# Local attention and low-rank stage: residual on TensorE, softmax in PSUM, head sums and GpSimd work in another order

**Profile.** How to read it: one execution, slowest core, us unless ns; L and a number is a source line. 1 busy time by engine, 2 the same in 40 slices (tenths; PEclk the granted TensorE clock), 3 DMA queues, 4 the chain that set the end, 5 groups by cost and what they waited for, 6 DMA issues and landing times. The chain is left out here.

```text
span 1119.2 us, 13710 instructions
## 1 busy us (share of the span) xinstructions
PE 1022.1 (91%) x4696; PEld 736.3 (66%) x4696; DVE 723.4 (65%) x1108; ACT 426.1 (38%) x1225; POOL 546.5 (49%) x389
## 2 busy tenths in 40 slices
PE   5688888787877999999999999999999978999998
PEld 1333333345646777777777777777777746888787
DVE  4899998885775777677776777765565544222223
ACT  3233332214112544545445554554444533212121
POOL 3566665545634775667657677673342002122121
PEclk9899998868888999999999999999999998999999
DMA  8000000001221333433334434431010006120001
GB/s 270 1 0 1 1 1 1 1 0 43 66 71 44 120 118 98 140 112 119 103 96 140 141 125 151 154 100 48 29 39 1 1 1 192 42 57 15 1 0 76
DMA packets 60964, 75.93 MB, mean 68 GB/s; under 512 B 8444, under 2 KB 44068, under 8 KB 60888
## 3 DMA queue, kind: packets, MB, share of 16 engines
q1 hardware_dynamic: 56032, 57.66, 16.2%
q0 software_dynamic: 4144, 17.04, 5.1%
q10 hardware_dynamic: 720, 0.36, 0.1%
HBM read 64.37 MB, written 10.68 MB: 67 GB/s over the span
## 5 line engine op out<-in xcount | busy, mean ns | idle before, releaser
L1359 POOL TENSOR_TENSOR shared<-shared 128x512 f32<-128x512 f32 x64 | 83.3, 1301 | 147.8 <-DVE shared L1510 147.4
L1431 ACT ACTIVATE c_xn<-c_xn,c_mn 128x64 f32<-128x64 f32 x256 | 85.9, 337 | 107.5 <-DVE c_mn L1524 107.5
L761 PE MATMUL ps<-woh,oh 128*128 128x512 f32 x256 | 103.7, 405 | 4.7 <-DVE ol L1536 4.7
L761 PE MATMUL ps<-xh,wqh 128*128 128x512 f32 x256 | 107.0, 418 | 0.0
L1508 DVE TENSOR_TENSOR shared<-ps,cs 128x512 f32<-128x512 f32 x80 | 55.1, 689 | 73.3 <-PE ps L763 73.3
L375 POOL TENSOR_TENSOR r<-r 128x1024 f32<-128x1024 f32 x32 | 77.1, 2408 | 50.7 <-DVE r L547 50.6
L763 PE MATMUL ps<-woh,ol 128*128 128x512 f32 x256 | 101.4, 396 | 0.0
L763 PE MATMUL ps<-xh,wql 128*128 128x512 f32 x256 | 101.1, 395 | 0.0
L762 PE MATMUL ps<-wol,oh 128*128 128x512 f32 x256 | 101.1, 395 | 0.0
L762 PE MATMUL ps<-xl,wqh 128*128 128x512 f32 x256 | 100.6, 393 | 0.0
L547 DVE TENSOR_TENSOR r<-ps,vpad 128x512 f32<-128x512 f32 x128 | 79.4, 684 | 22.4 <-PE ps L636 22.4
(11 more groups left out here) (177 smaller groups left out, 2436.4 us busy)
## 6 DMA issues: line engine op xcount, KB each, us to landing
stage<-in_wq SPq DMA_DIRECT2D x16, 512.0 KB, 4.2
stage<-in_wo SPq DMA_DIRECT2D x16, 512.0 KB, 3.9
w_wide<-dq SPq DMA_DIRECT2D x32, 172.0 KB, 2.8
wf<-w_wide SPq DMA_DIRECT2D x20, 256.0 KB, 3.1
qraw<-in_gate_qweight SPq DMA_DIRECT2D x16, 172.0 KB
qraw<-in_up_qweight SPq DMA_DIRECT2D x16, 172.0 KB
qraw<-in_down_qweight SPq DMA_DIRECT2D x10, 256.0 KB
w_down<-dq SPq DMA_DIRECT2D x10, 256.0 KB, 2.6
```

Source lines behind the costliest of these rows:

```text
L761: pe.matmul(dst, lh, rh, start=(first and c == 0), stop=False)
L1359: pool.tensor_tensor(qT[:, h * TPH:(h + 1) * TPH, :, p - 1, :], turn(ra), turn(rb), ALU.add)\
L1431: act.activation(part, part, ACT.Exp, scale=-1.0, bias=mn[:, c % 2, u:u + 1], accum_out=sm[:, c % 2, u:u + 1]).then_inc(exp_ready, 1)
```

**Old kernel.**

| what | value |
|---|---|
| median time | 1121.2 us |
| profiled execution: its time, its span | 1120.97 us, 1119.2 us |
| busy over the span: PE, DVE, ACT, POOL | 1022.1, 723.4, 426.1, 546.5 us |
| stretch 117.7 to 145.3 us, one tile of the local attention: PE, DVE, ACT, POOL busy | 22.94, 25.30, 8.60, 16.90 of 27.60 us; clock 0.94 |
| addition of the projection to x (L501), start to start of two tiles | 119.92 to 147.48 us |
| exponential (L448) and copy of a turned half (L431) in that stretch | 1.06 us, 1.02 us |
| stretch 276 to 300 us of the low-rank stage: PE, DVE, ACT, POOL busy | 20.00, 18.26, 5.50, 15.41 of 24.00 us |
| VectorE's repeats of the comparison of L1099, from 288.50 us on | 0.28 us each |
| GpSimd's eight bias additions (L1022) | 272.19 us, 10.05 us long |
| GpSimd's low halves of wk and wq (L217) behind them | 1.30 us and 2.43 us, from 282.20 us |
| last tile of the local attention added to x, start | 252.18 us |

**Task.**

```python
x = x + jnp.tanh(g_xattn[0]) * _L0_xattn_ref(_layernorm(x), ctx_4096, Wq, bq, Wk, bk, Wv, bv, Wo, bo)
x = x + jnp.tanh(g_ffn[0]) * _L0_ffn_ref(_layernorm(x), W_base, b_base, W_router, lora_A, lora_B)
...
def _L0_xattn_ref(x, cond, ...):            # 16 x 64 channels x 512 steps, 8 heads of 8, window 16
    q, k, v = Wq x + bq, Wk cond + bk, Wv cond + bv
    dots = jnp.einsum('bhdt,bhdtw->bhtw', qh, k_win) * scale
    attn = jax.nn.softmax(dots, axis=-1)    # over the 16 steps of the window
    out = jnp.einsum('bhtw,bhdtw->bhdt', attn, v_win)
    return Wo out + bo
...
def _L0_ffn_ref(x, W_base, b_base, W_router, lora_A, lora_B):   # 1024 tokens, 512 wide, 8 experts of rank 16
    topk_p, topk_i = jax.lax.top_k(softmax(xf @ W_router.T), 2)  # w: the two chances, to sum 1
    h = jnp.einsum('td,erd->ter', xf, lora_A)
    lora_out = jnp.einsum('ter,eor,te->to', h, lora_B, w) * 2.0
    return x @ W_base.T + b_base + lora_out
```

**Modification.** In the local attention the output weight is scaled by the gate once (`wo_gated`), the identity times x is the first matmul of the projection's group, and ScalarE writes the sum with the bias from PSUM to x. The shifted scores and their exponentials stay in PSUM (`T_win`, `T2`); the normalised ones go to SBUF. On TensorE one head sum stays ahead of the spread windows, and the others stand behind windows 3, 7 and 9 (before: two ahead, others behind 5 and 7); the second half is turned back behind window 2. VectorE's row statistics and normalisation of tile s+2 move ahead of the `r` products. In the low-rank stage GpSimd's low halves of wk and wq move ahead of that of W_base; its bias additions stand in one loop with the context's low halves and wait for the first `wx`. ScalarE's work is reordered to match.

```diff
@@ -234,6 +234,7 @@
         bias = sb("bias", [P, 4])
         gbo = sb("gbo", [P, 1])
+        wo_gated = sb("wo_gated", [P, P])
         graw = sb("graw", [P, 4])
         sel = sb("sel", [P, 2, 32])
@@ -266,7 +267,6 @@
         rstd_ready = sem("rstd_ready")
         xn_ready = sem("xn_ready")
-        xb_ready = sem("xb_ready")
         q_done = sem("q_done")
         q_ready = sem("q_ready")
@@ -300,7 +300,7 @@
         PARTS = WIN // GW
         PART_LAST = PARTS - 1
-        HEADS_AT = {5: 0, 7: 1}
+        HEADS_AT = {3: (0, 1), 7: (1, 0), 9: (1, 1)}
         def products(eng, qv, i, part):
@@ -411,11 +411,10 @@
                 act.activation(QB, QB, ACT.Identity, bias=bias[:, 0:1]).then_inc(q_ready, 1)
-            def biased(i):
-
-                act.wait_ge(xn_ready, i + 1)
-                act.wait_ge(gate_ready, 2)
-                act.activation(x[:, i, :], x[:, i, :], ACT.Identity, bias=gbo[:, 0:1]).then_inc(xb_ready, 1)
+            def output_out(i):
+
+                act.wait_ge(out_done, i + 1)
+                act.activation(x[:, i, :], M, ACT.Identity, bias=gbo[:, 0:1]).then_inc(x_ready, 1)
             def high_half(i, h):
@@ -441,15 +440,19 @@
             act.wait_ge(tables_landed, 48)
             act.activation(spread[:, :, :], spread_f[:, :, :], ACT.Copy).then_inc(spread_ready, 1)
-            for s in range(NT + 1):
+            act.wait_ge(w4_landed, 16)
+            act.activation(wo_gated[:, :], w4[:, 3, :], ACT.Copy, scale=gate[:, 0:1]).then_inc(gate_ready, 1)
+            for s in range(NT + 2):
                 i = s - 1
-                if s >= 1:
+                if 1 <= s <= NT:
                     act.wait_ge(shifted, s)
-                    act.activation(att[:, :, :, :], att[:, :, :, :], ACT.Exp, scale=float(LHD) ** -0.5)\
+                    act.activation(T2, T2, ACT.Exp, scale=float(LHD) ** -0.5)\
                        .then_inc(exp_ready, 1)
+                if s >= 2:
+                    output_out(s - 2)
                 if s + 1 < NT:
                     keys_values(s + 1)
-                if s >= 1:
+                if 1 <= s <= NT:
                     act.wait_ge(att_ready, s)
                     high_half(i, 0)
@@ -460,7 +463,6 @@
                     if s + 1 < NT:
                         queries(s + 1)
-                    biased(s)
@@ -494,11 +496,8 @@
                 products(dve, QB, i, part).then_inc(prod_ready, 1)
-            def add_output(i):
-
-                dve.wait_ge(out_done, i + 1)
-                dve.wait_ge(xb_ready, i + 1)
-                dve.scalar_tensor_tensor(x[:, i, :], M, gate[:, 0:1], x[:, i, :], ALU.mult, ALU.add).then_inc(x_ready, 1)
+            def next_sums(i):
+
                 dve.wait_ge(x_ready, i + 1)
                 row_sums(dve, g, st, i)
@@ -512,31 +511,33 @@
                     dve.wait_ge(fwd_done, s)
                     link(dve.tensor_reduce(mx[:, :, :], T_win.rearrange("p b w h -> p b h w"), AX.X, ALU.max))
-                    if s >= 2:
-                        dve.wait_ge(lo_ready, 2 * i)
-                    dve.tensor_tensor(att[:, :, :, :], T_win, mx[:, :, :].unsqueeze(2).broadcast_to([P, D // P, WIN, BH]),
+                    dve.tensor_tensor(T_win, T_win, mx[:, :, :].unsqueeze(2).broadcast_to([P, D // P, WIN, BH]),
                                       ALU.subtract).then_inc(shifted, 1)
                 if s < NT:
...
                 if 1 <= s <= NT:
                     dve.wait_ge(exp_ready, s)
-                    link(dve.tensor_reduce(sm[:, :, :], att[:, :, :, :].rearrange("p b w h -> p b h w"), AX.X, ALU.add))
+                    link(dve.tensor_reduce(sm[:, :, :], T_win.rearrange("p b w h -> p b h w"), AX.X, ALU.add))
                     link(dve.reciprocal(rs[:, :, :], sm[:, :, :]))
-                    dve.tensor_tensor(att[:, :, :, :], att[:, :, :, :],
+                    if s >= 2:
+                        dve.wait_ge(lo_ready, 2 * i)
+                    dve.tensor_tensor(att[:, :, :, :], T_win,
                                       rs[:, :, :].unsqueeze(2).broadcast_to([P, D // P, WIN, BH]), ALU.mult)\
                        .then_inc(att_ready, 1)
                 if s < NT:
                     part_of_products(s, 1)
+                if s + 2 < NT:
+                    statistics(s + 2)
                 if s == NT + 1:
                     row_indices(dve, g, link)
                 if s >= 2:
-                    add_output(s - 2)
+                    next_sums(s - 2)
                 if s == NT:
                     unpack_zeros(dve, g, link)
...
                     part_of_products(s, 2)
                 if s + 2 < NT:
-                    statistics(s + 2)
+                    normalise(s + 2)
                 if 1 <= s <= NT:
                     for n, w in enumerate(ORDER):
@@ -546,8 +547,6 @@
                         dve.tensor_tensor(r[:, w, :], RING[(2 + n) % 3], vpad[:, i % 3, w:w + D], ALU.mult)\
                            .then_inc(r_ready, 1)
-                if s + 2 < NT:
-                    normalise(s + 2)
             row_variances(dve, g, st)
@@ -594,10 +593,13 @@
                 if i >= 1:
                     pe.wait_ge(x_ready, i)
+                else:
+                    pe.wait_ge(gate_ready, 3)
+                pe.matmul(M, ident[:, :], x[:, i, :], start=True, stop=False)
                 for pair in range(WIN // 4):
                     pe.wait_ge(rsum_ready, 4 * i + pair + 1)
                     for w in (2 * pair, 2 * pair + 1):
-                        last = pe.matmul(M, w4[:, 3, :], r2[:, w, :], start=(w == 0), stop=(w == WIN // 2 - 1))
+                        last = pe.matmul(M, wo_gated[:, :], r2[:, w, :], start=False, stop=(w == WIN // 2 - 1))
                 last.then_inc(out_done, 1)
@@ -649,14 +651,14 @@
                     if s < NT:
                         reduce_heads(s, 0, 0)
-                        reduce_heads(s, 0, 1)
-                    turn_back(i, 1)
                     if i == 0:
                         pe.wait_ge(spread_ready, 1)
                     for n in range(WIN):
                         spread_window(i, n)
+                        if n == 2:
+                            turn_back(i, 1)
                         if s < NT and n in HEADS_AT:
-                            reduce_heads(s, 1, HEADS_AT[n])
+                            reduce_heads(s, *HEADS_AT[n])
                         if n == 11 and s + 1 < NT:
                             queries(s + 1)
@@ -1005,8 +1007,8 @@
                 if u == C_RING - 1:
                     store_tables()
-            load_piece(sp, a, g, 0, 0, Q23)
-            load_piece(sp, a, g, 0, 0, WV)
+                    load_piece(sp, a, g, 0, 0, Q23)
+                    load_piece(sp, a, g, 0, 0, WV)
             load_piece(sp, a, g, 0, 0, O01)
@@ -1014,30 +1016,39 @@
             pool.wait_ge(wh_ready, 1)
             pool.tensor_tensor(lal[:, :, :], la_raw[:, :, :], lah[:, :, :].bitcast(F32), ALU.subtract).then_inc(wl_ready, 1)
+            low_piece(pool, g, 0, 0, WK)
+            low_piece(pool, g, 0, 0, Q01)
             pool.wait_ge(wh_ready, 2)
             pool.tensor_tensor(wbl[:, :, :], wb_raw[:, :, :], wbh[:, :, :].bitcast(F32), ALU.subtract).then_inc(wl_ready, 1)
-            pool.wait_ge(gb_ready, 1)
-            for i in range(NT):
+
+            def bias_added(i):
                 pool.wait_ge(n["xn_ready"], i + 1)
                 pool.tensor_tensor(x[:, i, :], x[:, i, :], gb[:, :], ALU.add).then_inc(xb_ready, 1)
-            def scale_of_rows(i):
-                pool.wait_ge(var_ready, i + 1)
-                pool.tensor_tensor(g["rstd"][:, i:i + 1], g["veps"][:, i:i + 1], g["mhalf"][:, i:i + 1], ALU.pow)\
-                    .then_inc(rstd_ready, 1)
-
-            low_piece(pool, g, 0, 0, WK)
-            low_piece(pool, g, 0, 0, Q01)
-            for u in range(DC * NHALF):
+            def low_context(u):
                 c, h = u % DC, u // DC
                 t = slice(h * HALF, (h + 1) * HALF)
...
                 pool.tensor_tensor(cl[:, c, t], c_raw[:, u % C_RING, :], ch[:, c, t].bitcast(F32), ALU.subtract)\
                     .then_inc(cl_ready, 1)
-                if u % 2 == 1:
-                    scale_of_rows(u // 2)
+
+            def scale_of_rows(i):
+                pool.wait_ge(var_ready, i + 1)
+                pool.tensor_tensor(g["rstd"][:, i:i + 1], g["veps"][:, i:i + 1], g["mhalf"][:, i:i + 1], ALU.pow)\
+                    .then_inc(rstd_ready, 1)
+
+            low_context(0)
+            low_context(1)
+            pool.wait_ge(gb_ready, 1)
+            pool.wait_ge(wx_ready, 1)
+            bias_added(0)
+            bias_added(1)
+            for i in range(2, NT):
+                low_context(i)
+                bias_added(i)
+                if i - 2 < EARLY:
+                    scale_of_rows(i - 2)
             low_piece(pool, g, 0, 0, Q23)
-            scale_of_rows(EARLY - 1)
             low_piece(pool, g, 0, 0, WV)
```

(23 more changed lines are left out.)

**Predicted.** The prediction took VectorE to bound a local-attention tile. From 1121.2 us it subtracted 8 us for the local attention and 3 us for the low-rank stage, giving 1110 us, range 1102 to 1117.

**Outcome.** New time over old: 0.984, so faster.

The changed kernel takes 1103.6 us (median of 4 executions, 1102.7 to 1104.5) where the kernel before takes 1121.4 us (median of 4 as well): a ratio of 0.984, with a 95% interval of 0.9823 to 0.9857, or 17.8 us less. Its profiled execution took 1103.6 us with a span of 1101.8 us, 17.4 us less than the span before.

A forecast was written before the change was run, and what follows sets the result against it.

The forecast's parts named there:

- 8 us were expected of the local attention: Local attention: 2.5 us a tile off the path, part coming back as stalls; net 1.1 us over seven and a half tiles.
- 3 of the low-rank stage: Low-rank stage: 3 us won, with stretched VectorE operations and TensorE's 3.6 us wait gone, normalisations perhaps 1 to 2 us longer.
- VectorE bounds a tile: Local attention: VectorE is busy 25.30 of a tile's 27.60 us, the rest mostly waits for spread windows.
- its relief lies on the path: Local attention: residual addition (0.74 us), faster window sum (0.66) and wait before the first r product (1.09) give 2.5 us a tile.
- this delay: Local attention: the identity matmul adds two 0.43 us passes to the projection, delaying keys, values and the attention's split behind it.
- 0.6 to 1.5 us a tile of new stalls among the spread windows: Local attention: head sums, a turning back, a query matmul and transposes among windows fed through three banks stall a tile 0.6 to 1.5 us.
- the wait for wx: Low-rank stage: with GpSimd waiting for wx, stretched VectorE operations go and TensorE loses its wait of 3.6 us.
- the normalisations: Low-rank stage: low halves of wk and wq fall among the row normalisations and may stretch them by 1 to 2 us.
- the expert loop itself keeps its pace: Low-rank stage: the expert loop was expected to run at its old pace, with no gain or loss counted.
- The stated reason: Low-rank stage: one tiny VectorE operation took 4.96 us while GpSimd worked, repeats 0.28; holding GpSimd for wx should end the stretching.

**Why the total came out in the range, and the reasons in part did not.**

The forecast was 1110 us with a range of 1102 to 1117; 1103.6 us were measured. 8 us were expected of the local attention and 3 of the low-rank stage; 13.0 and 4.4 came. The total lies close to the fast end of the range, and part of what carried it there was in no term of the sum.

**Main cause: TensorE's order in the local attention.** Before, two head sums and the second turning back stood between the first turning back and the first spread window, so VectorE's r products began late. With that order put back alone into the changed kernel it took 1113.0 us instead of 1103.6; with the new order put alone into the kernel before, that took 1113.2 us instead of 1121.4. Either way the order is about half of the 17.8 us. The low-rank stage has 4.4 us. The remaining 4 to 5 us of the local attention were not separated; that VectorE now normalises a later tile ahead of its r products, for one, was not tried alone. From the start of the first turning back to the first r product the kernel before took 5.7 us (147.42 to 153.10 us), the changed one 4.2 (140.67 to 144.91) or 3.3 (115.27 to 118.57, where VectorE itself was the last).

**Step that failed: "VectorE bounds a tile", and its relief lies on the path.** VectorE's work did fall as forecast, by 1.3 to 1.4 us a tile. But with TensorE's old order and that relief a tile took 27.59 us, against 27.84 before: the relief became a wait of 2.58 us ahead of the first r product. The two engines' paths are nearly level, so the relief counts only once TensorE's order is mended, and then only in part. The softmax put back into SBUF cost 2.3 us (1105.9 us, with an interval that overlaps): its 0.66 us show in the tiles at full clock, but not in those at 0.94, where ScalarE, behind the projection, takes the scores only 1.03 us after VectorE has them ready. The residual put back on VectorE cost nothing (1102.4 us): the identity matmul that replaces it brings TensorE's first turning back to 10.7 us after the maximum that opens a tile's softmax, where it comes after 9.9 without it. The forecast had named this delay, but set no price of its own on it against the 0.74 us won.

**Step that was mis-sized: 0.6 to 1.5 us a tile of new stalls among the spread windows.** In a tile at full clock these waits are 0.29 + 0.30 + 0.30 + 0.35 = 1.24 us, against 0.23 + 0.44 + 0.34 = 1.01 before: 0.23 us more, and some 0.4 us more on the mean of five tiles. Three banks did hide head sums of 1.07 us almost wholly. With the wait at the front 0.9 us shorter on that mean and VectorE's work 1.3, a tile became 1.79 us shorter (27.84 to 26.05) instead of 1.1.

**What the prediction left out: TensorE's clock.** In nearly every tile of the kernel before TensorE waited some 3.6 us for GpSimd's low half; the transposes behind that wait took 1.5 to 2.0 us where they take 1.09 at full clock, and they stood on the path to the r products. In the changed kernel the wait is 2.65 us, and the clock averages 1.00 in one tile and 0.94 in another; those tiles take 25.39 and 26.47 us. Matmuls that nobody reads, put into TensorE's waits in the kernel before, brought it to 1108.8 us, the local attention 8.5 us earlier to its end, with no work of VectorE changed and TensorE's old order in place. In four tiles running VectorE then had no wait ahead of its first r product, where it had 1.0 to 1.3 us before. So in these tiles the old order cost that wait only together with the half clock. The Trainium skill says in "TensorE: Matmul & The Clock Gate", section "What's actually happening", that the array's clock is gated between 1.2 GHz and 2.4 GHz; the trace agrees with the two levels, 1.97 and 1.09 us for the same eight transposes. Order and clock are not independent, and their gains (8.2 us of the order alone, 8.5 of the filled waits in this stage) may not be added up; how much of the order's gain is work that no longer meets a slow clock stays open, as the two were not tried together.

**Low-rank stage: the wait for wx went, as forecast, and the normalisations lost 2.0 us** (from the stage's start to the first router matmul 8.25 us before, 10.21 after; 1 to 2 us forecast). The first expert's transpose therefore starts 1.8 us earlier in the stage (34.9 to 33.1 us after its start), not 3.6. The forecast's own terms, 3.6 less 1 to 2, make 1.6 to 2.6 us and not the 3 that it counted; that 4.4 came near to 3 is luck, for the larger part of it was put at nothing. **Step that failed: "the expert loop itself keeps its pace".** From the first transpose on it takes 31.68 us instead of 34.26: after a wait of 3.6 us the first two experts had run at a clock of 0.66, 8.12 us instead of 5.66. Filling that wait with idle matmuls, with wx as late as before, gave 5.70 us, so the clock is shown to be the cause of this part, the larger one of the stage's 4.4 us. The stated reason, GpSimd held back until wx is there, is not what paid: with its bias additions in front again the router operations were stretched to 1.3 us each, wx came 6.3 us later, and the kernel took 1102.8 us. The first expert began 1.1 us later in the stage, and the expert loop took 1.1 us less: a normalisation at its end, which takes 1.83 us beside a GpSimd operation in the changed kernel, fell behind that operation there and took 0.64. What the early low halves of wk and wq are worth by themselves was not tried.

**What to carry to other kernels.**

A wait on TensorE can cost twice: its own length, and the half clock of what comes behind it. Before shortening a neighbour's work, see whether the first matmuls behind a wait are on the path and slower than their like; matmuls into an idle bank are a cheap test. When two engines take turns with paths of nearly the same length, relief of the busier one alone can turn into a wait, as here: mend the order first, then take work away, and ask which engine the work goes to. A stretched operation, however striking its row, costs only what is left of it when the engine that needs the result gets there.

**What the runs showed of the hardware.**

- Useless matmuls gained 12.6 us (1121.4 to 1108.8), 8.5 of them in the local attention; VectorE's relief of 1.4 us a tile, with TensorE's old order, gained 2.7 there (256.60 to 253.91 us).
- The length of the wait alone did not decide the clock behind it. In the changed kernel waits of 2.65 us stood ahead of turnings back of 1.09 us (at 115.27 us) and of 1.80 us (at 140.67 us); in the kernel before with the new order, waits of 3.63 us ahead of 1.10 us and of 1.97 us.
- The mean clock of a stretch does not tell its cost. With the bias additions in front the expert loop had 0.88 over its 30.54 us, but 1.00 until 299 us and 0.61 in the last 9 us, where TensorE has little to do; it was shorter than the changed kernel's 31.68 us.
- The same sum over windows, with steps of 64 bytes, took 1.88 us from SBUF and 1.22 us from PSUM.
